# Attention result turned by VectorE in 32x32 blocks and placed by plain transfers; x, K/V weights, scratch and output as solid blocks in DRAM

### What does this kernel compute?

```python
# x: (2, 4096, 4096) float32; H = 32 heads of DH = 128, one K/V head
h = layernorm(x)
Q = (h @ Wq.T) as heads; K = h @ Wk.T; V = h @ Wv.T          # Q, K get RoPE
for i in range(0, S, 256):                                    # windows of 512, step 256
    s = sigmoid(Q[i:i+512] @ K[i:i+512].T * SCALE)
    wout = (s / s.sum(-1)) @ V[i:i+512]
    # the first half of wout is blended linearly with the second half of the window before
x = x + layernorm(out @ Wo.T)
g = layernorm(x)
base = g @ base_W.T
w = top2_of_softmax(g @ router_W.T), renormalised             # 8 experts, LoRA rank 16
y = base + 2 * sum_e w[e] * (g @ lora_A[e]) @ lora_B[e]
x = x + layernorm(y)
```

### What does the change do?

The per-head result is written per step into a small `bl`, and a VectorE instruction per step turns its 32x32 blocks into `blk`. Sixteen plain transfers per head then move 32-partition bands of `blk` to their place in `attn_T`. This leaves the tokens of an own tile in another order (tile t now holds 32-token pieces of four different 128-token tiles), so the copy of x for the residual comes from a second input `x_own` in that order, the x means kept per token are moved to it by 16 small transfers, and the host restores the order of the output. The inputs `x_ext` and the K/V weights, both scratch tensors and the output are laid out so that every transfer's DRAM side is one solid block, or two to four. The rows per partition of the x and K/V weight loads keep their length (8 KB).

```diff
...
         return nc.dram_tensor(name, list(shape), dt, kind="ExternalInput").ap()
-    x_ext = din("x_ext", (TEXT, D))
+    x_ext = din("x_ext", (NTX, 2, 128, 2048))
+    x_own = din("x_own", (NT, 2, 128, 2048))
     wq_l = din("wq_l", (H, 128, KT, DH))
-    wkv_l = din("wkv_l", (128, KT, 2 * DH))
+    wkv_l = din("wkv_l", (4, 128, 8, 2 * DH))
     wo_l = din("wo_l", (NSLAB, 4, 128, 8, OC))
...
     identity = din("identity", (128, 128))
-    out_hbm = nc.dram_tensor("out", [TOWN, D], F32, kind="ExternalOutput").ap()
-    z_dram = nc.dram_tensor("z_scratch", [TOWN, D], BF16, kind="Internal").ap()
-    xb_dram = nc.dram_tensor("xb_scratch", [TOWN, D], BF16, kind="Internal").ap()
+    out_hbm = nc.dram_tensor("out", [NT, 4, 128, 1024], F32, kind="ExternalOutput").ap()
+    z_dram = nc.dram_tensor("z_scratch", [NT, 4, 128, 1024], BF16, kind="Internal").ap()
+    xb_dram = nc.dram_tensor("xb_scratch", [NT, 2, 128, 2048], BF16, kind="Internal").ap()
...
-    bl = [sb(f"bl_{i}", (128, NT, DH), BF16, M1 + 15392 + 2048 * i) for i in range(2)]
+    blk = [sb(f"blk_{i}", (128, 4, NT, 32), BF16, M1 + 15392 + 2048 * i) for i in range(2)]
+    bl = [sb(f"bl_{i}", (128, 2, DH), BF16, U0 + 2304 + 512 * i) for i in range(2)]
...
                     for hf in range(2):
-                        sync.dma_start(out=xst[i % 3][:, 2048 * hf:2048 * hf + 2048], in_=x_ext[e * 128:(e + 1) * 128, 2048 * hf:2048 * hf + 2048]).then_inc(s_x[i % 3][hf], 16)
+                        sync.dma_start(out=xst[i % 3][:, 2048 * hf:2048 * hf + 2048], in_=x_ext[e, hf]).then_inc(s_x[i % 3][hf], 16)
...
+                sync.wait_ge(s_mx, NT)
+                for a in range(4):
+                    for i in range(4):
+                        sync.dma_start(out=mx8t[32 * a:32 * a + 32, 2 * i:2 * i + 2], in_=mx8n[32 * i:32 * i + 32, 2 * a:2 * a + 2]).then_inc(s_mxp, 16)
+
                 for h in range(H):
-                    sync.wait_ge(s_bl, 8 * (h + 1))
-                    sync.dma_start_transpose(out=attn_T[:, :, h, :], in_=bl[h & 1][:, :, :].rearrange("p b d -> p (b d)")).then_inc(s_at[h & 1], 16)
+                    sync.wait_ge(s_tr, 4 * (h + 1))
+                    for i in range(4):
+                        for j in range(4):
+                            sync.dma_start(out=attn_T[32 * j:32 * j + 32, 2 * i:2 * i + 2, h, :], in_=blk[h & 1][32 * i:32 * i + 32, j, :, :].rearrange("p (u t) c -> p u (t c)", u=2)).then_inc(s_at[h & 1], 16)
...
                         sync.wait_ge(s_z, 2 * (t - 1) + hf + 1)
-                    sync.dma_start(out=xb[hf][:, :], in_=xb_dram[t * 128:(t + 1) * 128, 2048 * hf:2048 * hf + 2048]).then_inc(s_xb[hf], 16)
+                    sync.dma_start(out=xb[hf][:, :], in_=xb_dram[t, hf]).then_inc(s_xb[hf], 16)
...
                     sync.wait_ge(s_z, 2 * t + hf + 1)
-                    sync.dma_start(out=z_dram[t * 128:(t + 1) * 128, 2048 * hf:2048 * hf + 2048], in_=proj[:, t, 2048 * hf:2048 * hf + 2048]).then_inc(s_sp1 if hf else s_sp0[t], 16)
-
-                sync.wait_ge(s_xbd, 16 * NT)
+                    sync.dma_start(out=z_dram[t, 2 * hf:2 * hf + 2].rearrange("q p c -> p q c"), in_=proj[:, t, 2048 * hf:2048 * hf + 2048].rearrange("p (q c) -> p q c", q=2)).then_inc(s_sp1 if hf else s_sp0[t], 16)
+
+                sync.wait_ge(s_xbd, 32 * NT)
                 sync.wait_ge(s_g, 48)
...
                         sync.wait_ge(s_add, 4 * t + k + 1)
-                        sync.dma_start(out=out_hbm[t * 128:(t + 1) * 128, 1024 * k:1024 * k + 1024], in_=stage(t, k)[:, :]).then_inc(s_os[t][k], 16)
+                        sync.dma_start(out=out_hbm[t, k], in_=stage(t, k)[:, :]).then_inc(s_os[t][k], 16)
                 for t in range(NT):
...
                 for p in range(4):
-                    gpsimd.dma_start(out=wkv[:, 8 * p:8 * p + 8, :], in_=wkv_l[:, 8 * p:8 * p + 8, :]).then_inc(s_wkv[p], 16)
+                    gpsimd.dma_start(out=wkv[:, 8 * p:8 * p + 8, :], in_=wkv_l[p]).then_inc(s_wkv[p], 16)
                 for h in range(H):
...
                         t = (h - 8) // 2
-                        gpsimd.dma_start(out=xb_dram[t * 128:(t + 1) * 128, :], in_=x_ext[(t + 2) * 128:(t + 3) * 128, :]).then_inc(s_xbd, 16)
+                        for hf in range(2):
+                            gpsimd.dma_start(out=xb_dram[t, hf], in_=x_own[t, hf]).then_inc(s_xbd, 16)
...
                             gpsimd.wait_ge(s_add, 4 * (t - 1) + k + 1)
-                        gpsimd.dma_start(out=zst[k][:, :], in_=z_dram[t * 128:(t + 1) * 128, 1024 * k:1024 * k + 1024]).then_inc(s_zl[k], 16)
+                        gpsimd.dma_start(out=zst[k][:, :], in_=z_dram[t, k]).then_inc(s_zl[k], 16)
                 for t in range(3, NT):
...
                         gpsimd.wait_ge(s_os[t - 2][k], 16)
-                    gpsimd.dma_start(out=zre[t - 3][:, :], in_=z_dram[t * 128:(t + 1) * 128, :]).then_inc(s_zr[t - 3], 16)
+                    gpsimd.dma_start(out=zre[t - 3][:, :].rearrange("p (q c) -> p q c", q=4), in_=z_dram[t].rearrange("q p c -> p q c")).then_inc(s_zr[t - 3], 16)
...
                             if early == 0:
-                                tensor.wait_ge(s_at[0], 16 * 15)
-                                tensor.wait_ge(s_at[1], 16 * 15)
+                                tensor.wait_ge(s_at[0], 256 * 15)
+                                tensor.wait_ge(s_at[1], 256 * 15)
                             group_matmul(early // 30, early % 30)
...
                         group_matmul(n, k)
-                tensor.wait_ge(s_at[0], 16 * 16)
-                tensor.wait_ge(s_at[1], 16 * 16)
+                tensor.wait_ge(s_at[0], 256 * 16)
+                tensor.wait_ge(s_at[1], 256 * 16)
                 for n in range(4):
...
                     if i < NT:
-                        vector.tensor_scalar(mx8t[:, i:i + 1], mv[p][:, 0:1], 1.0, None, ALU.mult).then_inc(s_mx, 1)
-                        vector.tensor_scalar(nmx8[:, i:i + 1], mv[p][:, 0:1], -1.0, None, ALU.mult).then_inc(s_nmx, 1)
+                        vector.tensor_scalar(mx8n[:, 2 * (i % 4) + i // 4:2 * (i % 4) + i // 4 + 1], mv[p][:, 0:1], 1.0, None, ALU.mult).then_inc(s_mx, 1)
...
                         vector.scalar_tensor_tensor(b2[qh][:, :], ps[4 + qh][:, 130:258], sm_m[p][:, qh:qh + 1], b1[qh][:, :], ALU.mult, ALU.add).then_inc(s_b2, 1)
-                    if c == 0 and h >= 2:
-                        vector.wait_ge(s_at[h & 1], 16 * (h // 2))
+                    if s >= 2:
+                        vector.wait_ge(s_tr, s - 1)
                     for qh in range(2):
                         vector.wait_ge(s_b2, 2 * s + qh + 1)
-                        vector.scalar_tensor_tensor(bl[h & 1][:, 2 * c + qh, :], ps[4 + qh][:, 260:388], sm_u[p][:, qh, 1:2], b2[qh][:, :], ALU.mult, ALU.add).then_inc(s_bl, 1)
+                        vector.scalar_tensor_tensor(bl[p][:, qh, :], ps[4 + qh][:, 260:388], sm_u[p][:, qh, 1:2], b2[qh][:, :], ALU.mult, ALU.add).then_inc(s_bl, 1)
                     for m in range(*rope_after[s]):
                         rope_op(8 + m // 4, m % 4)
+                    if c == 0 and h >= 2:
+                        vector.wait_ge(s_at[h & 1], 256 * (h // 2))
+                    vector.wait_ge(s_bl, 2 * s + 2)
+                    vector.transpose(blk[h & 1][:, :, 2 * c:2 * c + 2, :].rearrange("p j t c -> p t j c"), bl[p][:, :, :].rearrange("p t (j r) -> p t j r", j=4)).then_inc(s_tr, 1)
...
                     vector.bn_stats(bnp[:, t, s, :], proj[:, t, s * OC:(s + 1) * OC]).then_inc(s_st, 1)
+
+                vector.wait_ge(s_mxp, 256)
+                vector.tensor_scalar(nmx8[:, :], mx8t[:, :], -1.0, None, ALU.mult).then_inc(s_nmx, 1)
...
-                scalar.wait_ge(s_nmx, NT)
+                scalar.wait_ge(s_nmx, 1)
                 for t in range(3):
...
                     if t == 0:
-                        scalar.wait_ge(s_mx, NT)
+                        scalar.wait_ge(s_mxp, 256)
                     scalar.wait_ge(s_fve, t + 1)
...
     wkv = np.concatenate([Wk.T, Wv.T], axis=1)
-    wkv_l = np.ascontiguousarray(wkv.reshape(KT, 128, 2 * DH).transpose(1, 0, 2))
+    wkv_l = np.ascontiguousarray(wkv.reshape(4, 8, 128, 2 * DH).transpose(0, 2, 1, 3))
     wo_l = slabs(Wo)
...
         sinS_a = np.ascontiguousarray(np.concatenate([sinp_own[64:128], sinp_own[0:64]], axis=0))
+        x_own_a = x[b, t0:t0 + TOWN].reshape(2, 4, 4, 32, 2, 2048).transpose(2, 0, 4, 1, 3, 5)
         ck_e = np.zeros((TEXT, 2 * DH), dtype=np.float32)
...
         in_maps.append({
-            "x_ext": x_ext_a, "wq_l": wq_l, "wkv_l": wkv_l, "wo_l": wo_l, "base_l": base_l,
+            "x_ext": np.ascontiguousarray(x_ext_a.reshape(NTX, 128, 2, 2048).transpose(0, 2, 1, 3)), "x_own": np.ascontiguousarray(x_own_a).reshape(NT, 2, 128, 2048), "wq_l": wq_l, "wkv_l": wkv_l, "wo_l": wo_l, "base_l": base_l,
             "ar_l": ar_l, "b_l": b_l, "cosT": cosT_a, "sinS": sinS_a, "ck_l": ck_a,
...
         b, q = core // 4, core % 4
```

(9 more changed lines are left out.)

### Where does the old version spend its time?

The page is one execution under the profiler, slowest core; times in us unless marked ns, Lnnn a source line. Parts: engine busy times, 40 slices in busy tenths (PEclk is TensorE's granted clock), DMA queues, the critical chain, the costliest instruction groups (busy, mean ns, idle before and its releaser), DMA issues.

```text
span 1713.0 us, 28090 instructions; the slowest of 8 cores (1698.3 to 1713.0 us)
## 1 busy us (share of the span) xinstructions
PE 1631.4 (95%) x9824; PEld 870.7 (51%) x9824; DVE 693.9 (41%) x1960; ACT 637.0 (37%) x1063; POOL 71.8 (4%) x140
## 2 busy tenths in 40 slices
PE   3799999999999999999999999997899999999996
PEld 2566565656565666654444444443564444444442
DVE  3465467666676667651011000026731000000155
ACT  4577555555555555541000000027630000000154
POOL 0000000000000000000000000000000000000100
PEclk9799999999999999999999999998999999999998
DMA  9976466676654455373456424658625426542787
GB/s 248 262 229 134 63 100 95 92 97 99 96 89 67 63 73 79 66 118 58 78 88 99 73 50 76 123 90 257 173 53 102 76 42 111 102 73 41 160 245 274
DMA packets 66808, 193.28 MB, mean 113 GB/s; under 512 B 38000, under 2 KB 40560, under 8 KB 50288
## 3 DMA queue, kind: packets, MB, share of 16 engines
q0 software_dynamic: 17904, 121.74, 42.4%
q1 hardware_dynamic: 47328, 68.44, 14.6%
q10 hardware_dynamic: 1440, 1.31, 0.3%
HBM read 271.26 MB, written 33.55 MB: 178 GB/s over the span
## 4 chain that ended last, share of the span: by engine, by line
PE 82%; DMA 11%; ACT 3%; issue 2%; DVE 1%; ACTq 0%; DVEq 0%; POOL 0%; SPq 0%; POOLq 0%
PE ps_all L458 41%; PE ps_all L376 26%; PE ps_all L442 5%; PE ps_all L426 5%; DMA piece<-wo_l 5%; DMA piece<-base_l 2%; PE ps_all L387 2%; DMA wkv<-wkv_l 2%; DMA xb<-xb_scratch 1%; PE ps_all L367 1%; ACT proj L888 1%; PE ps_all L469 1%; PE ps_all L555 1%; DMA xst<-x_ext 1%; DMA attn_T<-bl 1%
## 5 line engine op out<-in xcount | busy, mean ns | idle before, releaser
L376 PE MATMUL ps_all<-ln1T,wq 128*128 128x512 bf16 x2048 | 505.7, 380 | 0.0
L458 PE MATMUL ps_all<-piece,attn_T 128*128 128x512 bf16 x2048 | 448.1, 380 | 4.0 <-DMA piece<-wo_l 3.8
L458 PE MATMUL ps_all<-piece,ln2T 128*128 128x512 bf16 x1984 | 440.6, 379 | 1.5 <-DMA piece<-base_l 1.5
L840 ACT ACTIVATE sig<-ps_all,kb 128x512 bf16<-128x512 f32 x384 | 263.2, 688 | 237.8 <-PE ps_all L426 236.8
L679 DVE BATCH_NORM_STATS2 bnp<-proj 128x6 f32<-128x512 bf16 x128 | 87.4, 691 | 639.7 <-ACT proj L869 639.7
L458 PEld LDWEIGHTS ps_all<-piece,attn_T 128*128 128x128 bf16 x2048 | 199.9, 98 | 246.0 <-issue 11.0
L869 ACT ACTIVATE proj<-ps_all 128x512 bf16<-128x512 f32 x128 | 75.6, 595 | 654.6 <-PE ps_all L458 351.5
L458 PEld LDWEIGHTS ps_all<-piece,ln2T 128*128 128x128 bf16 x1984 | 193.0, 98 | 233.0 <-issue 3.9
L376 PEld LDWEIGHTS ps_all<-ln1T,wq 128*128 128x128 bf16 x2048 | 200.0, 98 | 160.9 <-issue 1.1
L426 PE MATMUL ps_all<-qT,krT 128*128 128x256 bf16 x768 | 144.7, 273 | 2.0 <-ACT sig L840 2.0
L442 PEld LDWEIGHTS ps_all<-v_sb,sig 128*128 128x128 bf16 x1536 | 100.0, 98 | 31.6 <-issue 2.5
(11 more groups left out here) (91 smaller groups left out, 799.3 us busy)
## 6 DMA issues: line engine op xcount, KB each, us to landing
wq<-wq_l POOLq DMA_DIRECT2D x32, 1024.0 KB, 10.6
piece<-wo_l POOLq DMA_DIRECT2D x32, 1024.0 KB, 15.2
piece<-base_l POOLq DMA_DIRECT2D x31, 1024.0 KB, 14.9
xst<-x_ext SPq DMA_DIRECT2D x24, 1024.0 KB, 17.9
out<-ostage SPq DMA_DIRECT2D x32, 512.0 KB, 6.9
xb_scratch<-x_ext POOLq DMA_DIRECT2D x8, 1024.0 KB, 18.7
xb<-xb_scratch SPq DMA_DIRECT2D x16, 512.0 KB, 7.0
z_scratch<-proj SPq DMA_DIRECT2D x16, 512.0 KB, 7.7
```

The lines of the kernel that those rows point to most:

```text
L376: mm = tensor.matmul(ps[6 + (U & 1)][:, :], wq[h & 3][:, k, :], ln1T[:, k, 512 * half:512 * half + 512], start=(k == 0), stop=(k == KT - 1))
L458: mm = tensor.matmul(GB[n % 4][:, :], src[:, t, k, :], weights[:, k % 8, :], start=(k == 0), stop=(n < 64 and k == KT - 1))
L840: scalar.activation(out=sig[s % 3][:, 2 * u:2 * u + 2, :], in_=ps[u][:, :], func=AF.Sigmoid, scale=SCALE, bias=kb[:, b:b + 1]).then_inc(s_ ...
```

### How fast was the old version?

| | us |
|---|---|
| time, median of 3 runs | 1710.99 (1710.6 to 1713.78) |
| the profiled execution's own time | 1714.52 |
| its span (slowest core, core 2) | 1713.0 |
| spans of the eight cores | 1698.3 to 1713.0 |
| TensorE busy | 1631.4 (95%) |
| VectorE busy | 693.9 (41%) |
| ScalarE busy | 637.0 (37%) |

### What was predicted before the run?

TensorE was taken to bound the kernel where the change acts, in attention. Gains of 3 us, mainly from DRAM layout, against 1 us for the turn gave -2 us: 1709 us, range 1699 to 1717.

### Faster or slower?

New time over old: 1.0102, so slower.

The kernel after takes 1728.46 us (median of 4 executions, 1726.7 to 1731.88), the kernel before 1710.8 us beside it: ratio 1.0102, 95% interval [1.0083, 1.012]. It is slower by about 17.7 us.

The account below looks back on a forecast made before the run.

Parts of the forecast that it names:

- the turn and sixteen issues may land 3 us earlier or 1 us later; this gives 0.2 us at most.: At the last head, where TensorE idled 0.20 us before: new landing 3 us earlier to 1 us later, gain at most 0.2 us.
- The old transpose ended last only at the last head.: End of attention: old transpose issued at 760.49; TensorE had work until 770.74, went on at 770.95 after 0.20 us idle.
- The turn on VectorE: Attention stage: 128 more VectorE instructions, 0.3 to 0.5 us each, 40 to 65 us in all, 1 us on the path.
- The strongest rival in the prediction: Attention: turn costs nearer 1 us, delays blends, adds 0.1 us to each of 128 steps: about 1722 us; slower side 0.22.
- The solid blocks: DRAM layout: better memory pace in the first 80 us, counted 2 us; last output transfers may give 1 us.

### Why was the prediction wrong?

The prediction was 1709 us, a gain of 2 us; the kernel took 1728.46 us, above the range of 1699 to 1717. **The main cause is the serial issue of sixteen small transfers per head on SyncE.** At the last two heads that TensorE waited for, the sixteen issues took 11.4 and 11.9 us, where one DMA transpose was issued in 1.35 us in the median. TensorE stood still for 13.9 us in two waits, and the lower clock granted after them cost an estimated 3.5 us more. With the products on late heads moved behind the attention stage, and half of the last head's issues given to ScalarE, the kernel took 1715.61 us (ratio to before 1.0023) with everything else of the change in place: some 13.6 of the 17.7 us were back.

- **The step that failed: "the turn and sixteen issues may land 3 us earlier or 1 us later; this gives 0.2 us at most."** No row stood behind it. The issues were given no duration, though their number was in the diff. Measured, the turn of the last head began at 777.73 and its last transfer landed at about 791.3 us, 13.6 us later, where the transpose had landed 10.3 us after its issue: 3.3 us later, not at most 1. TensorE's cover was the same 13.1 us as before, so 3.48 us of idleness came out. With eight of the sixteen issued from ScalarE they took 6.8 us, and this idleness went.
- **"The old transpose ended last only at the last head."** True of the trace before, false of the program. TensorE also waits for head 29 when it starts its early products in the attention stage. The transpose for that head was issued at 729.41 on the profiled core and TensorE began at 735.93, so that wait cost nothing and left no row. With sixteen transfers the same wait cost 10.45 us, the larger part of the loss. The last of them was issued 10.4 us after the first and landed 4.58 us later. With that wait alone moved 28 products later the kernel took 1723.64 us, 5 to 8 us under the full change. It did not save more, as on its slowest core the last transfer then took 9.51 us to land.
- **A term that the prediction did not have: the clock after a wait.** The granted clock was 1.00 before the wait of 10.45 us and 0.50 for the 4.4 us of work after it; ten products took 4.43 us there instead of 2.32. After the wait of 3.48 us it was 0.50 for 2.7 us of work. Half of these 7.1 us of work is the estimate of 3.5 us.
- **The turn on VectorE, estimated at 0.3 to 0.5 us and 40 to 65 us in all, with 1 us on the path:** 0.445 us and 57.0 us, nothing measurable on the path. Added to the kernel before as idle work it left the time at 1711.24 us beside 1711.59. The strongest rival in the prediction, that the turn would pace the 128 steps of the attention stage and give 1722 us, named the right stage and sign with the wrong mechanism; that its 1722 us is nearer to the measured time is luck.
- **VectorE was held, but by the transfers out of its buffer.** It waits for a free `blk`, and TensorE waits for the blends behind that. Such a wait ends when the last transfer of the head two before has landed. With the turn and the placing alone, on the slowest core, this was seven times too late. Once the issues alone took 21.55 us where the buffer was wanted after 20.5 us; in the other six it was issue and landing together, up to 18.6 us from the start of the last issue on. TensorE waited 13.7 us for blends on that core; in the kernel after, VectorE's wait was 4.2 us on the profiled core and TensorE's for blends 1.4. The prediction had no term for this.
- **The solid blocks, counted as 2 us at the start and 1 us at the end:** alone they took 1710.49 us, ratio 0.9985 [0.9951, 1.0019], and the first sigmoid began at 180.0 us on the mean, as before. In the kernel after, which has them too, the DMA engines were 93 to 101% busy at 246 and 258 GB/s in the first 80 us, against 95 to 101% at 241 and 259 before. So the 2 us at the start did not come. The stretch from the last matrix product to the end was 13.3 us on the mean with the blocks alone and 14.3 before, in one profiled execution each; that agrees with the 1 us at the end but does not show in the time. The Trainium skill, in "DMA: Bandwidth & Descriptors", section Latency and other measured facts, reports copies slowed when rows stand a large power of two apart, with 512 KiB as its smallest pitch. Here the pitches were 16 and 32 KB, and no loss to be undone is seen.

What stays open: the 4 us that the kernel with the products moved and two issuers for the last head still takes over before. Its TensorE waited 3.9 us for blends on the profiled core, where before it waited 0.8, so late transfers out of `blk` can be most of it, but no run took that wait away. Why transfers are issued and land more slowly in the first half of the attention stage was not isolated; copies of x within DRAM and weight loads run there. Nor was why the first sigmoid spreads from 177.3 to 184.7 us over the cores after, against 178.7 to 181.3 before; the solid blocks alone spread from 177.2 to 181.4, and single profiled executions do not settle it.

### What carries over to other kernels?

When a change replaces one transfer by many small ones, multiply the issues by what one issue costs on that queue in a trace, add the time from the last issue to its landing, and set this sum, not the length of one transfer, against every wait on its semaphore. Look for those waits in the program and not in the list of waits: one that is met just in time leaves no row, and it is the first to cost something. Take the landing time from a stretch with the same other traffic: the same transfer landed 4.58 us after its issue in one kernel and 9.51 us in another, in which a weight load had just been issued. Issue and landing together must also be shorter than the time after which their buffer is written again.

### What did the runs show of the hardware?

- An issue on SyncE of a transfer within SBUF, 32 partitions by two rows of 256 bytes, took 0.585 us at least and 0.597 us in the median, and up to 2.9 us (9.2 us with the turn and placing alone). With eight issued from ScalarE and eight from SyncE side by side, they took 6.79 and 6.80 us, 0.85 us each; sixteen from SyncE took 11.85 us, 0.74 us each.
- At the last head the issue, not the 16 KB that a transfer moves, was the cost: the last transfer's 1.79 us from issue to landing stands at the end of 11.85 us of issues. It is not always so short: in the kernel after these transfers landed 1.8 us (least), 3.6 us (median) and 16.1 us (most) after their issue.
- TensorE's granted clock was 1.00 until it stood still for 10.45 us, and 0.50 in the first 4.4 us of work afterwards; after 3.48 us of standing still it was 0.50 for 2.7 us.
- VectorE turned 128 x 256 bf16 elements in 32x32 blocks in 444 to 447 ns, with the output strided.
